# One row of eight turned by DMA in the first attention, queries kept in SBUF, new order tables

## What was changed

In the first full attention (L0) the group of four tiles of the first row in the order is no longer turned by TensorE. GpSimd scales and splits it into halves, one DMA that transposes turns both halves, and the products of that group are the last of the head. L0 gets its own table of rows and banks; L2 keeps the old one. In all three attentions the queries stay in SBUF, in the bytes of `O`, where a head's output later overwrites its own queries; only the second operand, `q2`, is copied per head, within SBUF. L2's projection places its pairs of heads there from three staging buffers. The high half of the output weights is made by GpSimd, no longer by ScalarE. The core of the diff (`project_own` loses its copies and its store in the same way as `project`):

```diff
-FULL = Plan(order=(3, 4, 1, 6, 2, 7, 0, 5), bank=(0, 1, 3, 1, 3, 1, 0, 2), score=(12, 20, 17, 14, 11, 10, 10, 28),
+FULL_COSINE = Plan(order=(3, 1, 4, 6, 7, 0, 2, 5), bank=(0, 2, 0, 2, 0, 0, 1, 2), score=(38, 15, 33, 15, 17, 12, 52, 62),
+            add=(17, 14, 86, 12, 12, 17, 75, 15), exp=(58, 5, 68, 5, 6, 24, 9, 4), sums_read=1, inverted=1)
+FULL_PLAIN = Plan(order=(3, 4, 1, 6, 2, 7, 0, 5), bank=(0, 1, 3, 1, 3, 1, 0, 2), score=(12, 20, 17, 14, 11, 10, 10, 28),
             add=(15, 16, 26, 12, 14, 11, 13, 13), exp=(24, 7, 26, 7, 7, 4, 9, 6), sums_read=1, inverted=1)
...
+def plan_of(own, cosine):
+    return OWN_ROWS if own else FULL_COSINE if cosine else FULL_PLAIN
...
-            for t in range(NQ):
-                for bank in range(2):
-                    sp.wait_ge(emptied[bank], 1 + (t + 1))
-                sp.dma_start(qT_dram[:, :, at(t, P)].rearrange("h p n -> p h n"), qTs[t % 2]).then_inc(q_stored[t % 2], 16)
+            for t in range(NQ - 1):
+                sp.wait_ge(emptied[0], 1 + (t + 1))
+                sp.dma_start(q2[0:DH, :, at(t, P)], qT[0:DH, t, 0:2, :]).then_inc(first_in, 16)
+            sp.wait_ge(first_in, 16 * (NQ - 1))
         else:
...
-                        if j > 0:
-                            sp.dma_start(qT_dram[2 * j + n, at_row:at_row + DH, :], rows).then_inc(q_stored[0], 16)
-                            continue
-                        sp.dma_start(q1[at_row:at_row + DH, n, :], rows).then_inc(first_in, 16)
-                        if half is pair_hi:
+                        sp.dma_start(qT[at_row:at_row + DH, :, 2 * j + n, :],
+                                     rows.rearrange("p (t n) -> p t n", n=P)).then_inc(placed[j % STAGES], 16)
+                        if j == 0 and half is pair_hi:
                             sp.dma_start(q2[0:DH, n, :], rows).then_inc(first_in, 16)
                 load_second(sp, j)
-            sp.wait_ge(first_in, 16 * 6)
+            sp.wait_ge(first_in, 16 * 2)
+            sp.wait_ge(placed[0], 64)
...
             v.wait_ge(pair_split, j + 1)
+            wait(v, placed[j % STAGES], j // STAGES * 64)
...
             heads = tr16[:, 0, :].rearrange("p (a n) -> p a n", n=P)
-            a.activation(q1[:, :, at(t, P)], heads[:, 0:2, :], ACT.Copy)
-            a.activation(q2[0:DH, :, at(t, P)], heads[0:DH, 0:2, :], ACT.Copy)
-            a.activation(qTs[t % 2][:, 0:HALF, :], heads, ACT.Copy).then_inc(emptied[0], 1)
+            if t == NQ - 1:
+                a.activation(q2[0:DH, :, at(t, P)], heads[0:DH, 0:2, :], ACT.Copy)
+            a.activation(qT[:, t, 0:HALF, :], heads, ACT.Copy).then_inc(emptied[0], 1)
...
+            wait(a, placed[j % STAGES], j // STAGES * 64)
+            if j == STAGES:
+                a.wait_ge(first_in, 16 * 2)
...
+    DIRECT = 1 if cosine and not own else 0
+    TURNED = GROUPS - DIRECT
...
+    straight = [sb(f"straight{b}", [P, 2 * ONE_BANK], F16) for b in range(2 * DIRECT)]
+    flipped = [sb(f"flipped{b}", [P, 2 * ONE_BANK], F16) for b in range(2 * DIRECT)]
...
+    def no(u, g):
+        return TURNED * u + g - DIRECT
     def g_slot(u, g):
-        return (GROUPS * u + g) % RING
+        return no(u, g) % RING
+    def slot_free(eng, u, g):
+        n = no(u, g) - RING
+        if n >= 0:
+            eng.wait_ge(pv_done, n // TURNED * GROUPS + n % TURNED + 1)
...
-            sp.dma_start(q1[b], qT_dram[u, :, 0:RQ * P]).then_inc(q_in[b], 16)
-            sp.dma_start(q2[b][0:DH, :], qT_dram[u, 0:DH, 0:RQ * P]).then_inc(q_in[b], 16)
-        queries_stored(sp)
+            sp.dma_start(q2[b][0:DH, :].rearrange("p (t n) -> p t n", n=P), qT[0:DH, 0:RQ, u, :]).then_inc(q_in[b], 16)
+        queries_placed(sp)
+        def flip(u):
+            b = u % 2
+            sp.wait_ge(halved_lo, u + 1)
+            wait(sp, pv_done, (u - 1) * GROUPS)
+            sp.dma_start(flipped[b][:, :].rearrange("p (j n) -> p j n", n=P), straight[b][:, :],
+                         transpose=True).then_inc(flip_in[b], 16)
+        if DIRECT:
+            flip(0)
         for u in range(2, H):
             load_q(u)
             load_bias(sp, cosine, own, bias, bias_sb, bias_in, u,
                       lambda p: wait(sp, row_added, count(u, RQ, p + 1 - 2 * RQ)))
             load_next(sp, u - 2)
+            if DIRECT:
+                flip(u - 1)
+        if DIRECT:
+            flip(H - 1)
...
-                wait(pe, q_in[b], u // 2 * 32)
+                wait(pe, q_in[b], u // 2 * 16)
...
-                pe.matmul(out[:, c:c + w], q1[b][:, r * P:(r + 1) * P],
+                pe.matmul(out[:, c:c + w], qT[:, r, u, :],
...
         def turn(u, i):
+            if i < 4 * DIRECT:
+                return
             if i in start:
                 wait(pe, exp_done, count(u, RQ, start.index(i) + 1))
             g, j = divmod(i, 4)
-            bank = (GROUPS * u + g) % TURNS
+            bank = no(u, g) % TURNS
             if j == 0:
-                wait(pe, lo_ready, count(u, GROUPS, g + 1 - TURNS))
+                wait(pe, lo_ready, no(u, g) + 1 - TURNS)
             last = pe.transpose(t_ps[bank][:, j * P:(j + 1) * P], prob[u % 2][:, i * P:(i + 1) * P], ident[:, :])
             if j == 3:
                 last.then_inc(turned, 1)
         def weigh(u, g):
-            slot = g_slot(u, g)
-            if g == 0:
+            if g == DIRECT:
                 wait(pe, o_taken, count(u, 1, 1 - SUMS))
-            wait(pe, lo_ready, count(u, GROUPS, g + 1))
+            if g < DIRECT:
+                pe.wait_ge(flip_in[u % 2], (u // 2 + 1) * 16)
+                hi_of, lo_of = (flipped[u % 2][:, n * ONE_BANK:(n + 1) * ONE_BANK] for n in range(2))
+            else:
+                pe.wait_ge(lo_ready, no(u, g) + 1)
+                hi_of, lo_of = pT_hi[g_slot(u, g)], pT_lo[g_slot(u, g)]
             for j in range(4):
                 r, c = tiles[4 * g + j]
                 key_tile = NT - key_tiles[r] + c if cosine else c
                 sums = o_ps[u % SUMS][:, r, :]
-                hi, lo = pT_hi[slot][:, j * P:(j + 1) * P], pT_lo[slot][:, j * P:(j + 1) * P]
+                hi, lo = hi_of[:, j * P:(j + 1) * P], lo_of[:, j * P:(j + 1) * P]
...
             late = (spot + 1) // 4 - 1 - LAG
-            if (spot + 1) % 4 == 0 and late >= 0:
+            if (spot + 1) % 4 == 0 and late >= 0 and late % GROUPS >= DIRECT:
                 weigh(*divmod(late, GROUPS))
-        for g in range(GROUPS - LAG, GROUPS):
+                if DIRECT and late % GROUPS == GROUPS - 1:
+                    weigh(late // GROUPS, 0)
+        for g in list(range(GROUPS - LAG, GROUPS)) + [0] * DIRECT:
             weigh(H - 1, g)
...
-                wait(v, turned, count(u, GROUPS, -GROUPS))
+                wait(v, turned, count(u, TURNED, -TURNED))
+                if DIRECT:
+                    wait(v, halved_lo, u - 1)
...
         def split(u, g):
-            slot, bank = g_slot(u, g), (GROUPS * u + g) % TURNS
-            wait(v, hi_ready, count(u, GROUPS, g + 1))
-            wait(v, pv_done, count(u, GROUPS, g + 1 - RING))
+            if g < DIRECT:
+                return
+            slot, bank = g_slot(u, g), no(u, g) % TURNS
+            v.wait_ge(hi_ready, no(u, g) + 1)
+            slot_free(v, u, g)
             v.scalar_tensor_tensor(out=pT_lo[slot][:, :], in0=t_ps[bank][:, :], scalar=P_SCALE,
...
-            if u == SPLIT_OUT and g == 0:
-                a.wait_ge(out_in, 32)
-                a.activation(W_hi[:, :, :], W[:, :, :], ACT.Copy).then_inc(w_hi, 1)
...
+        def halve(u):
+            row = prob[u % 2][:, 0:ONE_BANK]
+            wait(pool, exp_done, count(u, RQ, 1))
+            halves = straight[u % 2]
+            if u > 1:
+                pool.wait_ge(flip_in[u % 2], u // 2 * 16)
+            pool.tensor_tensor(row, row, keep["p_scale"][:, :].to_broadcast([P, ONE_BANK]), ALU.mult).then_inc(halving, 1)
+            pool.wait_ge(halving, 2 * u + 1)
+            pool.tensor_copy(halves[:, 0:ONE_BANK], row).then_inc(halving, 1)
+            pool.wait_ge(halving, 2 * u + 2)
+            pool.tensor_tensor(halves[:, ONE_BANK:2 * ONE_BANK], row, halves[:, 0:ONE_BANK], ALU.subtract).then_inc(halved_lo, 1)
+        if DIRECT:
+            halve(0)
         for u in range(H):
             if not own:
                 subtract(u)
+                if DIRECT and u + 1 < H:
+                    halve(u + 1)
...
-                pool.wait_ge(w_hi, 1)
+                if j == 0:
+                    pool.wait_ge(out_in, 32)
+                pool.tensor_copy(W_hi[:, j, :], W[:, j, :]).then_inc(w_hi, 1)
+                pool.wait_ge(w_hi, j + 1)
                 pool.tensor_tensor(W_lo[:, j, :], W[:, j, :], W_hi[:, j, :].bitcast(F32), ALU.subtract).then_inc(w_lo, 1)
...
+        keep["qT"] = keep["O"][:, :, :].bitcast(F16).rearrange("p t (h n) -> p t h n", n=P)
...
-                first_q = [held.enter_context(nc.sbuf_tensor(f"{L}_first_q{n}", [P, 2, S], F16)) for n in range(2)]
```

(71 more changed lines are left out.)

2 lines of the change are left out of this document (removed).

## The computation

```python
xn = ln(x, g_norm)
q = (xn @ Wq).reshape(b, n, HEADS, DIM_HEAD).transpose(0, 2, 1, 3)     # 16 heads of 64
k, v = split(xn @ Wkv)                                                  # one key head for all
k = concatenate([null_key, k]); v = concatenate([null_value, v])
q = l2norm(q) * q_scale;  k = l2norm(k) * k_scale
sim = einsum('bhid,bjd->bhij', q, k) * SCALE + attn_bias                # causal
attn = softmax(sim)
out = einsum('bhij,bjd->bhid', attn, v).transpose(0, 2, 1, 3).reshape(b, n, HEADS * DIM_HEAD)
x = x + ln(out @ Wout, g_out)
```

## The kernel as it stood

| | before |
|---|---|
| median of 3 runs | 878.02 us |
| profiled execution, its own time | 879.2 us |
| its span, slowest core | 877.5 us (cores: 868.3 to 877.5) |
| granted TensorE clock of the cores | 0.972 to 0.978 |
| busy PE / DVE / ACT / POOL | 792.7 / 721.4 / 602.0 / 261.1 us |
| L0: first score, last score starts | 134.5 us, 318.0 us |
| L2: first score, last score starts | 510.1 us, 698.0 us |
| L3: first score, last score starts | 783.8 us, 852.6 us |
| store of 512 KB of queries in runs of 256 bytes (L0) | 3.8 us to landing |

### One profiled run, no edit

How to read it: one execution, slowest core, us unless ns; L and a number is a source line. 1 busy time by engine, 2 the same in 40 slices (tenths; PEclk the granted TensorE clock), 3 DMA queues, 4 the chain that set the end, 5 groups by cost and what they waited for, 6 DMA issues and landing times.

```text
span 877.5 us, 22043 instructions; the slowest of 8 cores (868.3 to 877.5 us)
## 1 busy us (share of the span) xinstructions
PE 792.7 (90%) x8295; PEld 605.9 (69%) x8295; DVE 721.4 (82%) x1558; ACT 602.0 (69%) x1302; POOL 261.1 (30%) x449
## 2 busy tenths in 40 slices
PE   5878879999999999799998999999999988876995
PEld 2425546878888879678885468788888878444774
DVE  7756888999999988767785469999999969574995
ACT  2336678999999975423234279999999932465993
POOL 1900000334443323419201003333343327001561
PEclk9879999999999999999999999999999999988999
DMA  5002235556533300013224849888888220126540
GB/s 134 0 12 45 72 83 113 137 106 142 138 80 73 85 2 1 30 32 86 61 49 110 227 127 279 242 245 223 224 247 228 101 59 1 49 56 164 149 137 14
DMA packets 78138, 95.68 MB, mean 109 GB/s; under 512 B 31884, under 2 KB 53288, under 8 KB 78032
## 3 DMA queue, kind: packets, MB, share of 16 engines
q1 hardware_dynamic: 76992, 93.23, 40.4%
q10 hardware_dynamic: 1040, 1.05, 0.5%
HBM read 84.09 MB, written 9.38 MB: 107 GB/s over the span
## 4 chain that ended last, share of the span: by engine, by line
PE 51%; DVE 28%; issue 11%; ACT 7%; DMA 2%; SPq 1%; PEldq 0%; DVEq 0%; POOL 0%; PEld 0%; ACTq 0%; POOLq 0%
DVE L0a_pT_lo L1635 7%; PE L2a_t_ps L1575 7%; DVE L0a_prob L1626 4%; PE L2a_s_ps L1559 3%; PE L2a_s_ps L1563 3%; PE L3a_t_ps L1575 2%; PE L2a_o_ps L1591 2%; PE L2a_o_ps L1593 2%; PE L2a_o_ps L1592 2%; PE L2p_q_ps L1059 2%; PE L2p_tr_ps L1059 2%; PE L0p_q_ps L1014 1%; PE tables_h_ps L583 1%; DMA L_first_q<-qT 1%; PE tables_scale_ps L573 1%
## 5 line engine op out<-in xcount | busy, mean ns | idle before, releaser
L1626 DVE CUSTOM_DVE_ANT_0 L2a_prob<-L2a_s_ps,L_bias,NS 128x512 f32<-128x512 f32 (+7 forms) x128 | 101.5, 812 | 4.6 <-PE L2a_s_ps L1563 3.1
L1626 DVE CUSTOM_DVE_ANT_0 L0a_prob<-L0a_s_ps,L_bias,NS 128x512 f32<-128x512 f32 (+7 forms) x128 | 101.4, 812 | 2.7 <-PE L0a_s_ps L1563 2.7
L1664 ACT ACTIVATE L2a_prob<-L2a_prob,L2a_ext 128x512 f32<-128x512 f32 (+7 forms) x128 | 98.9, 775 | 5.4 <-DVE L2a_ext L1626 5.4
L1664 ACT ACTIVATE L0a_prob<-L0a_prob,L0a_ext 128x512 f32<-128x512 f32 (+7 forms) x128 | 98.9, 774 | 3.6 <-DVE L0a_ext L1626 3.5
L1575 PE MATMUL L0a_t_ps<-ident,L0a_prob 128*128 128x128 f32 x576 | 100.5, 280 | 0.6 <-ACT L0a_prob L1664 0.5
L1575 PE MATMUL L2a_t_ps<-ident,L2a_prob 128*128 128x128 f32 x576 | 100.4, 280 | 0.5 <-ACT L2a_prob L1664 0.5
L1635 DVE SCALAR_TENSOR_TENSOR L0a_pT_lo<-L0a_t_ps,L0a_pT_hi 128x512 f16<-128x512 f32 x144 | 94.8, 686 | 2.8 <-ACT L0a_pT_hi L1673 2.7
L1635 DVE SCALAR_TENSOR_TENSOR L2a_pT_lo<-L2a_t_ps,L2a_pT_hi 128x512 f16<-128x512 f32 x144 | 94.8, 685 | 2.8 <-ACT L2a_pT_hi L1673 2.7
L1673 ACT ACTIVATE L2a_pT_hi<-L2a_t_ps 128x512 f16<-128x512 f32 x144 | 83.4, 591 | 2.1 <-PE L2a_t_ps L1575 0.9
L1673 ACT ACTIVATE L0a_pT_hi<-L0a_t_ps 128x512 f16<-128x512 f32 x144 | 82.0, 589 | 1.0 <-PE L0a_t_ps L1575 0.2
L1575 PEld LDWEIGHTS L0a_t_ps<-ident,L0a_prob 128*128 128x128 f32 x576 | 64.8, 141 | 6.1 <-ACT L0a_prob L1664 1.6
(11 more groups left out here) (527 smaller groups left out, 2478.3 us busy)
## 6 DMA issues: line engine op xcount, KB each, us to landing
L_bias<-table SPq DMA_DIRECT2D x32, 512.0 KB, 4.9
L_bias<-in_fside_16xSxS SPq DMA_DIRECT2D x16, 512.0 KB, 8.2
L_first_q<-qT SPq DMA_DIRECT2D x28, 256.0 KB, 3.2
L_bias<-in_fside_16xSxS SPq DMA_DIRECT2D x16, 448.0 KB, 7.2
L_bias<-in_fside_16xSxS SPq DMA_DIRECT2D x16, 384.0 KB, 8.2
qT<-O SPq DMA_DIRECT2D x10, 512.0 KB, 3.8
L_bias<-in_fside_16xSxS SPq DMA_DIRECT2D x16, 320.0 KB, 6.1
O<-shares SPq DMA_DIRECT2D x16, 256.0 KB, 3.6
```

Of the source, the lines that this page charges most:

```text
L1626: v.tensor_tensor_reduce(out=prob[par][:, at:at + n], in0=score_tile(p), in1=src, scale=unscale, scalar=NS[:, u, r:r + 1], op0=ALU.add, op ...
L1664: a.activation(prob[par][:, at:at + n], prob[par][:, at:at + n], ACT.Exp, bias=ext[par][:, r:r + 1], scale=-1.0, accum_out=rsum[u % 3][:, ...
```

## On the chip

Run time went down by 1.6%.

The kernel takes 0.9841 of its time before (95% interval 0.9812 to 0.9869), which is 878.05 x 0.9841 = 864.1 us (878.05 us is the median before with one more run). In most executions of the changed kernel some cores had a lower granted clock, so the ratio is of those without (863.9 and 863.6 us) and the median over all, 877.59 us, is not used; the profiled execution had cores 4 and 5 at 0.94, and what follows is read from the other six, above all core 7 (span 858.9 us, clock 0.975), as the last experiment is read without its cores 0 and 1.

The account below looks back on a forecast made before the run. TensorE, VectorE and ScalarE were taken to share the bound of L0's attention, 11.53 us a head. Gains of 9 + 3 + 2 + 1 = 15 us gave 878 - 15 = 863 us, between 853 and 874 us.

Parts of the forecast that it names:

- 9 us of gain in L0's attention: L0's attention: cutting work on TensorE, VectorE and ScalarE, which share the bound, saves 0.55 us a head, 16 heads.
- 3 in L0's projection: L0's projection: seven tiles lose two ScalarE copies, 0.39 and 0.25 us a tile; part becomes another wait, 3 us gained.
- 2 in L3: L3: third and fourth heads no longer wait for queries from DRAM, one wait being 10.50 us; only 2 us taken.
- 1 in L2's attention: L2's attention: it only loses ScalarE's copy of the output weights, 1 us gained.
- L2's projection as even: L2's projection: queries placed in 256-byte runs from three staging buffers, taken as even, with a small loss possible.
- The new tables may not win all of it: L0's attention: the reason given for taking 0.55 us a head from the cut on three engines.
- strongest way to the other side: TensorE waits about 1.2 us per L0 head, 256-byte runs cost L2's projection 8 us: about 890 us; slower has chance 0.08.

Follow-up runs that it names:

- the last experiment: The changed kernel with L2's projection placing pairs after the first in runs of 1,024 bytes (last pair 512) instead of 256: that stage 41.8 us, ratio 0.9842 to the kernel before.

## Afterwards

### Why the prediction was right, and where its terms were off

The forecast was 863 us; the kernel takes 864.1 us. It added up 9 us of gain in L0's attention, 3 in L0's projection, 2 in L3 and 1 in L2's attention, and took L2's projection as even. The stages give 12.0, 2.1, 4.4 and 1.0 us of gain, 4.3 us of loss in L2's projection, and 0.3 us of gain in what lies between, 15.5 us in all. So the steps were right in kind, but that the sum is met to within 1 us is luck: two terms were 5.4 us too small together, and one that was put at nothing cost 4.3.

**The main cause of the gain: L0's attention, 189.4 to 177.4 us; forecast 9 us.** Taking the turning of one group of nine off TensorE, VectorE and ScalarE, together with the table made for it, is worth 10.3 us: with all nine groups back on TensorE and the old table back, and all else as changed, the stage took 187.7 us. The step was that the three engines share the bound of a head, so that this cut shortens it by 0.55 us; the head went from 11.53 to 10.85 us. The 1.7 us left are ScalarE's copy of the output weights, which GpSimd now makes. The forecast counted it in L2 only, where the stage gained 1.0 us; in L0 one copy of 1.91 us had made one head 13.24 us long, and it was put at nothing.

**The bound was shared, but one price was wrong.** The forecast took 0.70 us for TensorE's four transposes, the group's busy time shared out over its instructions. Four transposes more per head lengthened the changed head by 0.43 us. Busy times by group count overlap: with the change, the transposes (82.8 us) and the products of the turned groups (58.4, 58.3 and 58.3) alone add up to 257.8 us in a stage of 177.4. One low half more on VectorE, an operation of 0.69 us, lengthened the head by 0.51 us. So each engine can take time back by itself, as the forecast had it: with TensorE's part of the group put back a head takes 11.28 us, with VectorE's 11.36, and so, as an estimate from these two, neither cut alone would have gone far below the 11.53 of before, where both together reach 10.85. ScalarE was not loaded by itself after the change; that its one copy had cost 1.7 us before says that it had little to spare either.

Which engine held the head before is less sure. The chain of waits then had VectorE's low half (34%) and its addition of the biases (18%) and no TensorE, and with the change it was 96% TensorE's. But with the new table and all nine groups on TensorE it was 87% TensorE's as well, and with VectorE's low half more it stayed 90% TensorE's although only VectorE had got more to do. The lengths of the heads decide here, not the chain.

**"The new tables may not win all of it" missed what the tables do.** The forecast treated the table as a small discount on a gain that the engines make. The runs show that neither half works alone: the row turned by DMA with the old table takes 192.7 us in this stage, 5.0 us more than with all groups on TensorE; the new table without it takes 205.2 us, 17.5 us more; both together 177.4 us, 10.3 us less. In both halves no engine is busy throughout a head. It seems that with a group gone from three engines' programs the same look-ahead numbers put the remaining work in a worse order; this is a reading, and no run separates it. Which entry does it (the order of rows, the banks or the look-ahead) was not tried, and stays open.

**GpSimd, SyncE's queue and the DMA as the way to lose.** The forecast's strongest way to the other side was that TensorE waits for them 1.2 us in every head. It did not come: GpSimd's three operations take 1.04, 0.61 and 1.16 us where 3.1 were allowed, its work is 7.92 us in a head of 10.85, and the DMA landed in 3.1 us. TensorE never waited for it.

**L0's projection, forecast 3 us, measured 2.1** (3.0 to 3.3 in five of the six other runs, which all kept this part, and 2.0 in the sixth): ScalarE's two extra copies, 0.39 and 0.25 us a tile for seven tiles, 4.5 us in all, were on the chain, as read, and their removal gave about half to three quarters of that.

**L2's projection, forecast even, measured 4.3 us slower.** Placing the queries in 256-byte runs made four times as many packets of the same bytes and raised the DMA engines' share from 0.68 to 0.86. SyncE's issues of bias rows grew from 0.57 us to 0.61 to 1.07, one to 2.44, it came late to the border of the stages, and TensorE waited there for 4.9 us. With runs of mostly 1,024 bytes, all else the same, the stage went from 45.3 to 41.8 us, so the length of the runs is shown to be the cause of about 3.5 us of it. The Trainium skill, "DMA: Bandwidth & Descriptors", section "Why small descriptors are slow (HBM only)", says that SBUF-to-SBUF transfers do not suffer from small pieces; the same page's "Specifications" ask for at least 512 bytes for line rate. These transfers are from SBUF to SBUF, and the measurement decides for the second: they do suffer here. I had seen 512 KB in 256-byte runs land in 3.8 us in L0 and took that as harmless; but that store went to DRAM, and in the 80 us around it (60 to 140 us) the queue took only 26.9% of the DMA engines' time, with two bias loads beside it.

**L3's attention, forecast 2 us, measured 4.4.** The mechanism was right: TensorE's waits for queries fell from 6.5 to 2.1 us on core 7, where they had been longest, and fell on all of the six cores but one. The size was too small, and it left out ScalarE's copy of the output weights, which was on the chain of waits for 1.2 to 1.3 us before, on each of the six cores. With all of L0 as before but the rest of the change kept, the stage is at 70.4 us, so this gain has nothing to do with the split row. No run separates the queries from the copy.

### What to carry to other kernels

Where several engines are busy for all of a loop's period, price what is taken off by what one more of it adds to the period, not by busy time over count: here four transposes cost 0.43 us and not 0.70. Do not take the chain of waits for the answer: it was 96% TensorE's, and one operation more on VectorE still cost 0.51 us a head. Look for work that runs only once, too: one copy of 1.91 us on a busy engine cost 1.7 us. Work taken out of a software pipeline needs its look-ahead table made anew; judge the two together, since either alone can be slower than neither. And before a store is replaced by small runs within SBUF, look at what else uses the DMA queue at that time and who waits for the engine that issues.

### What the runs showed of the hardware

A DMA that transposes 128 x 1,024 values of 16 bits from SBUF to SBUF took 1.26 us of SyncE's time to issue (2.46 at most) and landed 3.1 us after (6.5 at most), beside the bias loads, without TensorE waiting. A float32 transpose of 128 x 128 in a full stream costs TensorE 0.11 us (0.43 / 4; the chain of waits has six in a row in 0.69 us), where its row shows 279 ns. Two DMA streams of nearly equal bytes, 5.83 and 6.09 MB, took 0.68 of 31.0 us and 0.86 of 34.8 us of the 16 engines: 58 against 79 us of engine time per MB, for packets four times as many. With runs of mostly 1,024 bytes it was 0.77 of 31.3 us for 5.74 MB, 67 us per MB.
